# Handing an attention stage over to a routed expert stage inside its last slots, on one core

## The chip, the core and the metric
The program runs on 1 core of one Trainium2 chip. The metric is device time in microseconds (us) of the whole program; lower is better. "Profiled execution" is one such run of which a trace was kept; its span is the time from the first to the last instruction.

## The reference, cut to what matters
Input x is 8 batches x 512 tokens x 128 values; 16 heads of 64; 8 experts with 352 hidden values, each token goes to its best 2.

```python
mod = (silu(c) @ wmod).reshape(8, 6, 1, 128)          # sa, ca, ga, sb, cb, gb per batch
h = layernorm(x) * (1 + ca) + sa
x = x + ga * attention(h, Wq, Wk, Wv, Wo, rel_bias)   # relative position bias, softmax over 512 keys
h = layernorm(x) * (1 + cb) + sb
scores = h @ Wg.T;  topk_scores, topk_idx = top_k(scores, 2)
y = (silu(h W1[e]) * (h W2[e])) W3[e]                 # for each expert e
out = sum over the 2 chosen experts of score * y
x = x + gb * out
```

## The kernel before
**Two blocks.** `attention` ends in one `nc.Block` (from L323), `experts` is another (first instruction of it in the trace on L1517). A block's end is a meeting point: no engine starts the next one until all five have finished, and SP and POOL finish only when the transfers that they wait for have landed. The order of the instructions of each engine is written by hand; engines meet only at semaphores.

**Attention.** For each batch b there are 8 slots, one for a pair of heads (`slot(b, p)` on each engine). PE forms scores for the row maxima (`maxima_scores`, L1158) and the transposed scores (`scores_a` L1207, `scores_b` L1219), DVE adds the near bias (`near_bias`, L920) and finds maxima (L909), ACT exponentiates into `probs` (L746), POOL adds the four key tiles of `probs` (L590, L595) so that PE can form the denominators with a matrix of minus ones (`denominators`, L1256). PE multiplies with the values (`weighted_values`, L1236). The inverse of a denominator is a logarithm and an exponential on ACT (L758, L762), a residue on POOL (`inverse_residue`, L579), and a refinement and the scaling of the outputs on DVE (L927, L936). The outputs of pair p-1 are finished in slot p; those of the last pair of the last batch after the last slot. Then comes the output projection (L1359), the gate and the residual (L945, L952) and the statistics of the next layer norm (L956).

**Routing.** Rows of batch r (its normalised tokens with score and destination, 130 words) are routed during batch r+1's slots: scores, best two, one-hot, ranks by triangular matmul (`ranks`, L1190), `find_slots` (L641 to L649) and 8 indirect transfers on POOL (`send`, L658) that put the rows into `rows_dram`, sorted by expert: 2 of these follow slot 7, the other 6 go in the next batch's slots, and for r = 6 after everything else of POOL. Batch 7 has no batch behind it: `experts` routes it at its start, with normalisation, transpose, scores, choice and ranks (L1655 to L1713, L1773 to L1792), and 8 sends (L1527). At the same place `experts` loads the expert weights (8 + 3 transfers, L1473, L1476), splits w1 and w2 into a high part (ACT, L1551) and a low part (DVE, L1670), computes the table of the first 49 tiles (`early_tiles`, `tile_table`), and loads rows.

**Tile loop.** 71 tiles of 128 rows. The first 49 (EARLY) are full tiles of batches 0 to 6, the other 22 (LATE) take the rest and batch 7. SP loads a tile's rows into a ring of 8 (L1492); PE transposes them (L1805), forms two products of three passes (L1816 to L1818), transposes the hidden tile (L1825) and multiplies with w3 (L1834); ACT and DVE split the rows (L1567, L1722), apply SiLU (L1573) and the product (L1730) and copy the hidden tile (L1737); ACT scales the result (L1578) and POOL scatters it to `y_dram` with an indirect transfer (L1537). Hidden transposes alternate between two PSUM banks. DVE computes the table of the late tiles in one piece in iteration 3 (`late_tiles`, L1641 on). After row load 8, SP loads x1 (8 transfers) and the gates; before row load 49 it sends 8 rows of padding (L1485), one by one with a register load each, and waits for them.

**End.** When all 71 results have landed, SP loads the pairs of results (`load_pairs`, L1501, 512 KB each, four buffers) and DVE does three operations for each batch (L1757, L1760, L1764); SP stores each batch (L1510).

Of the kernel before, what the change touches and what calls it, by code (L numbers as in the profile page):

```python
# [14 lines left out]
F32 = mybir.dt.float32  # L15
# [6 lines left out]
P = 128  # L22
# [20 lines left out]
ROUTE_W = 2 * NE + MAXT + 1 + NE * NE + 2 * TILES  # L43
# [12 lines left out]
def shape_constants():  # L56
# [21 lines left out]
    for kt in range(NT):  # L78
# [3 lines left out]
                            np.tril(np.ones((NE, NE))).ravel(), np.arange(TILES), np.arange(TILES) * P])  # L82
# [24 lines left out]

def build(nc, x, wq, wk, wv, wo, rel_bias, wg, w1, w2, w3, cT, wmod, onehot, pick, ident, flip,
# [10 lines left out]
    with ExitStack() as whole:  # L119
        def keep(name, shape, dt=F32):  # L120
            return whole.enter_context(nc.sbuf_tensor(name, shape, dt))

        modT = keep("modT", [P, 6, B])
        stats2 = keep("stats2", [P, NT, 6])
        eye = keep("eye", [P, P])
        wg_sb = keep("wg_sb", [P, NE])
        tri_sb = keep("tri_sb", [P, P], BF16)
        ones = keep("ones", [P, P], BF16)
        lead_sb = keep("lead_sb", [P, 2 * NE])
        dest_sb = keep("dest_sb", [P, B, NT, 2], U32)  # L130
        ext = keep("ext", [P, NT, 2, ROW])
        x_out = keep("x_out", [P, NT, D])
        taken = keep("taken", [P, 2, NT + 1, NE], BF16)
        r_sent = [whole.enter_context(nc.semaphore(f"r_sent_{j}")) for j in range(2 * NT)]
        ps = whole.enter_context(nc.psum_tensor("ps", [P, 8, 512], F32))
        attention(nc, ps, x, wq, wk, wv, wo, rel_bias, cT, wmod, onehot, pick, ident, flip, wg, tri, route, dest,
                  x1_dram, line_dram, line_bf_dram, far_dram, gate_dram, rows_dram, modT, stats2, eye,
                  wg_sb, tri_sb, ones, lead_sb, dest_sb, ext, x_out, taken, r_sent)
        experts(nc, ps, w1, w2, w3, route, pads, x1_dram, gate_dram, rows_dram, y_dram, modT, stats2, eye,
                wg_sb, tri_sb, ones, lead_sb, dest_sb, ext, x_out, taken, r_sent, out)  # L140


def attention(nc, ps, x, wq, wk, wv, wo, rel_bias, cT, wmod, onehot, pick, ident, flip, wg, tri, route, dest,
              x1_dram, line_dram, line_bf_dram, far_dram, gate_dram, rows_dram, modT, stats2, eye,
              wg_sb, tri_sb, ones, lead_sb, dest_sb, ext, x_out, taken, r_sent):
    with ExitStack() as ctx:
# [7 lines left out]
        wqk_h = sb("wqk_h", [P, 2, H * DK], F32R)  # L154
        wqk_l = sb("wqk_l", [P, 2, H * DK], F32R)
        wv_h = sb("wv_h", [P, H * DK], F32R)
        wv_l = sb("wv_l", [P, H * DK], F32R)
        wo_sb = sb("wo_sb", [P, NP, D])
        bias_qk = sb("bias_qk", [P, H, T1W], BF16)
        bias_kq = sb("bias_kq", [P, H, BANDW])  # L160
        probs = sb("probs", [P, 2, 2, NT, S])
        v_sb = sb("v_sb", [P, NT, H * DK])
        h_hi = sb("h_hi", [P, S], F32R)
        h_lo = sb("h_lo", [P, S], F32R)
        h_tmp = sb("h_tmp", [P, S])
# [8 lines left out]
        k_bf = sb("k_bf", [P, 2, S], BF16)  # L174
        q_bf = sb("q_bf", [P, 2, S], BF16)
        row_max = sb("row_max", [P, NT, DK + NT])
# [6 lines left out]
        x_in = sb("x_in", [P, NT, D])  # L183
        xn = sb("xn", [P, NT, D])
# [3 lines left out]
        small = sb("small", [P, 8, B])  # L188
        g_attn = sb("g_attn", [P, B, D])
        mv2 = sb("mv2", [P, NT, 2])  # L190
        root = sb("root", [P, NT])
        root_t = sb("root_t", [P, NT])
        nmr2 = sb("nmr2", [P, NT])
        score = sb("score", [P, NT, NE])
        best = sb("best", [P, NT, 8])
        best_at = sb("best_at", [P, NT, 8], U32)
        best_f = sb("best_f", [P, NT, 2])
        chosen = sb("chosen", [P, NT, 2, NE])
        place = sb("place", [P, NT, NE])
        chosen_place = sb("chosen_place", [P, NT, 2, NE])  # L200
        slot_f = sb("slot_f", [P, NT, 2])
        slot_at = sb("slot_at", [P, NT, 2], U32)
# [34 lines left out]
        r_stats = sem("r_stats"); r_aggr = sem("r_aggr"); r_log = sem("r_log"); r_root = sem("r_root")  # L237
        r_chain = sem("r_chain"); r_norm = sem("r_norm"); r_refined = sem("r_refined"); r_xt = sem("r_xt"); r_mod = sem("r_mod")
        r_gate = sem("r_gate"); r_score = sem("r_score"); r_best = sem("r_best"); r_top = sem("r_top"); r_taken = sem("r_taken")
        r_back = sem("r_back"); r_ext = sem("r_ext"); r_rank = sem("r_rank"); r_place = sem("r_place")  # L240
        ext_free = sem("ext_free"); ext_ready = sem("ext_ready"); r_found = sem("r_found")
# [11 lines left out]
        def stream_sem(name, per_batch):  # L253
            s = sem(name)
            counted.append((s, per_batch))
            return s
# [35 lines left out]
        wo_mm = stream_sem("wo_mm", 1)  # L292
# [14 lines left out]
        def others(h):  # L307
            return slice(DK * (1 - h), DK * (1 - h) + DK)

        def at(b, per_batch, c):  # L310

            return (b + 1) * per_batch + c

# [1558 lines left out]
```

## Time and profile before
| | us |
|---|---|
| median of 3 runs (lowest, highest) | 1277.56 (1275.4, 1279.25) |
| profiled execution, its own time | 1278.58 |
| its span | 1276.7 |
| busy in the span: PE, DVE, ACT, POOL | 1146.6, 931.5, 730.8, 745.0 |
| last attention matmuls of a slot end | 1031.7 |
| `experts` block starts | 1056.5 |
| first product of tile 0 | 1078.4 |
| last scatter of a result issued | 1250.9 |

How to read it: a timeline row gives the start and the length of an instruction (or of a run of them) in us from the span's start, its engine, line, what it writes and reads, and in brackets how long the engine had been idle and what ended that. DMA rows on SPq are the issues, not the transfers. "x4" counts matmul passes, of which an f32 matmul needs more than one.

### The profile page before, as it was taken

To read this page: it belongs to the slowest core of one execution; us is meant where nothing else is said; L and a number is where in the kernel's file an instruction comes from. 1 tells how busy PE (TensorE), PEld (TensorE's weight loads), DVE (VectorE), ACT (ScalarE), POOL (GpSimd) and SP (SyncE) were. 2 spreads that over 40 slices of the span, in tenths; PEclk is the share of its full clock that TensorE was granted. 3 is DMA by queue.
4 is the path that set the end of the run, shared out by engine and by line. 5 is a ranking of instruction groups with operands and counts; after the bars stand their busy time and mean duration, and the time that the engine had idled before them with its cause. 6 is when DMAs were issued, how large, how long until landed. Compare 5 with 4: busy or idle time off the path is not lost. (4 is left out here: it accounts for less than half of the span.)

```text
span 1276.7 us, 20170 instructions
## 1 busy us (share of the span) xinstructions
PE 1146.6 (90%) x5620; PEld 651.8 (51%) x5620; DVE 931.5 (73%) x2539; ACT 730.8 (57%) x1209; POOL 745.0 (58%) x596
## 2 busy tenths in 40 slices
PE   4779999999999999999999999999999973899791
PEld 1345445444644464445445544644464343899791
DVE  5566886788588858986896789588858836566365
ACT  4526666576576757665667566576756623344340
POOL 0014765567586757685767667686757763344241
PEclk9679999999999999999999999999999985999896
DMA  7724554545365446563654545365436405422226
GB/s 195 248 67 102 132 130 102 118 111 132 81 152 130 108 96 136 116 146 87 137 122 113 124 110 128 86 145 135 110 90 142 102 19 196 127 64 64 59 60 208
DMA packets 111859, 150.98 MB, mean 118 GB/s; under 512 B 16652, under 2 KB 55964, under 8 KB 111672
## 3 DMA queue, kind: packets, MB, share of 16 engines
q1 hardware_dynamic: 107432, 140.78, 46.5%
q0 software_dynamic: 4320, 8.92, 2.1%
q8 instruction: 49, 0.80, 0.3%
q14 instruction: 58, 0.48, 0.1%
HBM read 34.86 MB, written 15.08 MB: 39 GB/s over the span
## 5 line engine op out<-in xcount | busy, mean ns | idle before, releaser
L590 POOL TENSOR_TENSOR half_sum<-probs 128x1024 f32<-128x1024 f32 x128 | 303.8, 2374 | 207.1 <-ACT probs L746 199.4
L909 DVE CUSTOM_DVE_ANT_0 ps<-ps,bias_qk 128x512 f32<-128x512 f32 x512 | 344.4, 714 | 69.4 <-PE ps L1158 65.7
L746 ACT ACTIVATE probs<-ps 128x1024 f32<-128x1024 f32 x256 | 257.3, 1022 | 51.2 <-DVE ps L920 50.8
L1236 PE MATMUL ps<-probs,v_sb 128*64 128x512 f32 x1024 | 264.1, 617 | 3.9 <-DVE o_sb L936 3.9
L920 DVE TENSOR_TENSOR ps<-ps,bias_kq 128x218 f32<-128x218 f32 (+1 forms) x512 | 197.9, 437 | 75.4 <-PE ps L1219 75.2
L595 POOL TENSOR_TENSOR key_sum<-half_sum 128x512 f32<-128x512 f32 x128 | 186.0, 1453 | 51.7 <-PE ps L1256 42.2
L1207 PE MATMUL ps<-qa,kab 128*128 128x512 f32 x512 | 169.8, 433 | 23.6 <-ACT probs L746 19.0
L1219 PE MATMUL ps<-qb,kab 128*128 128x512 f32 x512 | 154.2, 403 | 0.0
L1537 POOL DMA_INDIRECT y_dram<-y_sb,rows x71 | 68.2, 960 | 101.2 <-ACT y_sb L1578 101.2
L1158 PEld LDWEIGHTS ps<-k_bf,q_bf 64*128 64x128 bf16 x512 | 24.6, 93 | 183.8 <-DVE row_max L909 118.6
L752 ACT ACTIVATE sums<-ps 128x512 f32<-128x512 f32 x64 | 38.3, 598 | 137.3 <-PE ps L1256 137.3
L579 POOL TENSOR_TENSOR residue<-sums,inv_sum 128x512 f32<-128x512 f32 x64 | 81.9, 1279 | 58.1 <-ACT inv_sum L762 58.0
L1207 PEld LDWEIGHTS ps<-qa,kab 128*128 128x128 f32 x512 | 82.2, 190 | 61.6 <-ACT probs L746 40.6
L768 ACT ACTIVATE qb<-ps 4x512 fp32r<-4x512 f32 x128 | 75.4, 589 | 64.7 <-PE ps L1144 62.1
L1236 PEld LDWEIGHTS ps<-probs,v_sb 128*64 128x64 f32 x1024 | 57.5, 136 | 103.1 <-issue 103.1
L1219 PEld LDWEIGHTS ps<-qb,kab 128*128 128x128 f32 x512 | 93.7, 189 | 31.8 <-issue 12.5
L1158 PE MATMUL ps<-k_bf,q_bf 64*128 64x512 bf16 x512 | 100.5, 389 | 6.3 <-DVE row_max L909 6.3
L1737 DVE COPY hidT<-ps 128x384 f32<-128x384 f32 x71 | 39.6, 557 | 44.6 <-PE ps L1825 39.1
L909 DVE DVE_READ_ACCUMULATOR2_ANT row_max<- 128x1 f32 x512 | 72.1, 141 | 0.0
L724 ACT ACTIVATE q_hi<-ps 128x512 fp32r<-128x512 f32 x64 | 38.3, 598 | 57.9 <-PE ps L1135 57.9
L1256 PE MATMUL ps<-key_sum,minus_ones 128*64 128x512 f32 x256 | 69.0, 616 | 2.7 <-ACT score L788 2.7
L1578 ACT ACTIVATE y_sb<-ps,rows 128x128 f32<-128x128 f32 x71 | 26.1, 368 | 75.5 <-PE ps L1834 75.5
(231 smaller groups left out, 1950.6 us busy)
## 6 DMA issues: line engine op xcount, KB each, us to landing
kab<-k_hi SPq DMA_DIRECT2D x128, 256.0 KB, 4.0
qa<-q_hi SPq DMA_DIRECT2D x256, 128.0 KB, 3.1
kab<-k_lo SPq DMA_DIRECT2D x128, 128.0 KB, 3.6
qb<-q_lo SPq DMA_DIRECT2D x128, 128.0 KB
rows<-rows_dram SPq DMA_DIRECT2D x71, 65.0 KB, 1.9
x_in<-x SPq DMA_DIRECT2D x16, 256.0 KB, 3.3
y_in<-y_dram SPq DMA_DIRECT2D x8, 512.0 KB, 5.1
bias_qk<-line_bf_dram SPq DMA_DIRECT2D x1, 3584.0 KB, 14.8
```

What stands on the lines that cost most here:

```text
L579: nc.gpsimd.tensor_tensor(residue[:, :], sums[:, :], inv_sum[:, :], ALU.mult).then_inc(residue_ready, 1)
L590: nc.gpsimd.tensor_tensor(half_sum[:, :], pr[:, 0:2, :].rearrange("p t s -> p (t s)"), pr[:, 2:4, :].rearrange("p t s -> p (t s)"), ALU.ad ...
L595: nc.gpsimd.tensor_tensor(key_sum[:, h, :], half_sum[:, 0:S], half_sum[:, S:], ALU.add).then_inc(keys_summed, 1)
L746: nc.scalar.activation(probs[:, p % 2, h, kt:kt + 2, :], ST[:, kt:kt + 2, :], ACT.Exp).then_inc(p_ready, 1)
L768: nc.scalar.activation(qb[o:o + NT, p % 2, h, :], MX[o:o + NT, 0, :], ACT.Copy).then_inc(m_placed, 1)
L909: nc.vector.tensor_tensor_reduce(out=MX[:, i % 2, :], in0=MX[:, i % 2, :], in1=bias_qk[:, (2 * p + h) % H, off:off + S], scale=1.0, scalar ...
L920: ins = nc.vector.tensor_tensor(ST[:, kt, lo:hi], ST[:, kt, lo:hi], bias_kq[:, 2 * p + h, off:off + hi - lo], ALU.add)
L1158: nc.tensor.matmul(MX[:, h, :], q_bf[rows(h), p % 2, t * P:(t + 1) * P], k_bf[rows(h), p % 2, :], start=True, stop=True).then_inc(mx_mm, 1)
L1207: nc.tensor.matmul(ST[:, kt, :], kab[:, p % 2, h, 0, kt * P:(kt + 1) * P], qa[:, p % 2, h, :], start=True, stop=False)
L1219: ins = nc.tensor.matmul(ST[:, kt, :], kab[:, p % 2, h, 1, kt * P:(kt + 1) * P], qb[:, p % 2, h, :], start=False, stop=True)
L1236: ins = nc.tensor.matmul(PV[rows(h), :], v_sb[:, kt, n * DK:(n + 1) * DK], probs[:, p % 2, h, kt, :], start=kt == 0, stop=kt == NT - 1)
L1256: ins = nc.tensor.matmul(MISC[rows(h), :], minus_ones[:, :], key_sum[:, h, :], start=True, stop=True)
```

## The change
Weights, rows ring, routing buffers and their semaphores are now created once for both blocks, at addresses that attention buffers have given up (w1/w2 over the projection weights, their high parts over `bias_qk`, w3 over `bias_kq`, the ring over `k_bf`/`q_bf`). In the last slot of the last batch and after it, `attention` loads and splits the weights, computes the first tile table, sends all 8 groups of batch 6, and loads the first 8 tiles' rows. POOL leaves the last pair's key sums out: PE forms its denominators from `probs` itself and DVE its residue. `residual` of the last batch moves to the start of `experts`. Batch 7 is routed inside the tile loop in pieces; the late table is 5 pieces with 16 segments in place of 8; the hidden transpose has one PSUM bank; the pair loads of batches 0 to 6 are issued before the last results are out, DVE finishes 3 batches within the last three iterations, and the stores are issued by ACT.

```diff
 # attention, SP, after the last slot
-                store_x1(B - 1)
-                sp.wait_ge(x1_stored, at(B, 16, 0))
+                sp.wait_ge(kq_mm, at(B - 1, 2 * NP, 2 * NP))
+                sp.wait_ge(v_mm, at(B - 1, 2 * NT, 2 * NT))
+                for j in range(NSLICE):
+                    for i, w in enumerate((w1, w2)):
+                        sp.dma_start(k.w12_raw[:, i, j * SL:(j + 1) * SL], w[:, j * SL:(j + 1) * SL]
+                                     ).then_inc(k.in_w12[j], 16)
+                sp.wait_ge(r_back, B - 1)
+                sp.dma_start(k.consts, route[0:1, 2 * NE:]).then_inc(k.in_consts, 16)
+                sp.dma_start(rows_dram[NE * REGION:], pads[NE * P:]).then_inc(k.padded, 16)
+                sp.wait_ge(banded, at(B - 1, 4 * NP, 4 * NP))
+                for c, (r0, n) in enumerate(HCH):
+                    sp.dma_start(k.w3_sb[0:n, c, :, :], w3[r0:r0 + n]).then_inc(k.in_w3, 16)
+                sp.wait_ge(k.table_ready, 1)
+                sp.wait_ge(mx_mm, at(B - 1, 8 * NP, 8 * NP))
+                for j in range(2 * NT):
+                    sp.wait_ge(r_sent[j], 16 * (B - 1))
+                for i in range(RING):
+                    first = sp.value_load(k.off_i[0:1, i:i + 1], min_val=0, max_val=NROWS - P)
+                    sp.dma_start(k.rows[:, i, :], rows_dram[bass.ds(first, P)]).then_inc(k.rows_in[i], 16)
 # attention, POOL
+                        if (b, p) == (B - 1, NP - 1):
+                            continue
...
-                        send(b - 1, (0, 1))
+                        send(b - 1, (0, 1) if b < B - 1 else range(2 * NT))
...
-                inverse_residue(B - 1, NP - 1)
-                send(B - 2, (2, 3, 4, 5, 6, 7))
 # attention, ACT: high_weights(0) in the last slot between exponentials 1 and copy_sums, then
-                copy_sums(B - 1, NP - 1)
-                log_sums(B - 1, NP - 1)
+                high_weights(1)
+                high_weights(2)
+                act.wait_ge(sum_mm, at(B - 1, NP, NP))
+                act.wait_ge(inv_refined, at(B - 1, NP, NP - 1))
+                nc.scalar.activation(inv_sum[:, :], MISC, ACT.Ln, scale=-1.0).then_inc(log_ready, 1)
                 inverse_sums(B - 1, NP - 1)
+                high_weights(3)
 # attention, DVE: count_tiles() before near_bias 2 of the last slot, order_tiles() after it, then
+                early_table()
+                low_weights(0)
+                low_weights(1)
+                dve.wait_ge(inv_ready, at(B - 1, NP, NP))
+                nc.vector.tensor_tensor(residue[:, :], MISC, inv_sum[:, :], ALU.mult).then_inc(residue_ready, 1)
                 refine_inverse(B - 1, NP - 1)
                 scale_outputs(B - 1, NP - 1)
-                gate_attention(B - 1, ST[:, :, 0:D])
-                residual(B - 1)
+                low_weights(2)
+                low_weights(3)
 # attention, PE
+                pe.wait_ge(p_ready, at(B - 1, 4 * NP, 4 * NP))
+                pe.wait_ge(sums_copied, at(B - 1, NP, NP - 1))
+                for kt in range(NT):
+                    for h in range(2):
+                        ins = nc.tensor.matmul(MISC[rows(h), :], minus_ones[:, :], probs[:, (NP - 1) % 2, h, kt, :],
+                                               start=kt == 0, stop=kt == NT - 1)
+                ins.then_inc(sum_mm, 1)
                 for kt in range(NT):
                     weighted_values(B - 1, NP - 1, kt)
-                denominators(B - 1, NP - 1, False)
 # experts
+        PAIRS = ((0, 1), (2, 3), (4, 5, 6), (7,))
+        ROWT, ATT, HIDT, YB = 4, 5, 6, 7
+        R_TURN, R_GATE, R_BACK, R_RANK = 3, 5, 7, 10
+        R_BEST, R_HOT, R_TAKE, R_PLACE = 7, 8, 9, 12
+        R_FIND, R_SEND, R_TABLE = 10, 11, 14
+        PADS, LOADS = 28, 10
+        EARLY_OUT = 3
 # experts, SP
+                for i in range(RING, TILES):
+                    if PADS <= i < PADS + NE:
+                        e = i - PADS
+                        if e == 0:
+                            sp.wait_ge(pads_ready, 1)
+                        first = sp.value_load(k.pad_i[0:1, e:e + 1], min_val=0, max_val=NE * REGION - P)
+                        sp.dma_start(rows_dram[bass.ds(first, P)], pads[e * P:(e + 1) * P]).then_inc(k.padded, 16)
...
+                    if LOADS <= i < LOADS + 2 * L and (i - LOADS) % 2 == 0:   # x1 of batch (i - LOADS) / 2
...
+                for j in range(len(PAIRS) - 1):
+                    for b in PAIRS[j]:
+                        load_pairs(b, j)
                 for j in range(RING):
                     sp.wait_ge(y_sent[j], 16 * len(range(j, TILES, RING)))
+                load_pairs(L, len(PAIRS) - 1)
 # experts, POOL: normalises batch 7 (4 tensor_scalar), then
                 for i in range(TILES):
+                    if R_SEND <= i < R_SEND + 2 * NT:
+                        send(i - R_SEND)
                     pool.wait_ge(y_ready, i + 1)
 # experts, DVE
+                residual()
                 low_rows(0)
                 for i in range(TILES + 1):
-                    if i == 3:
-                        late_tiles()
...
+                    if i == 0:
+                        refine_root()
...                       # best_experts 7, one_hot 8, take 9, places 12, late table 14 to 18
+                    if i == TILES - EARLY_OUT:
+                        dve.wait_ge(in_gate, 16)
+                        dve.wait_ge(in_x1, 16 * L)
+                    if TILES - EARLY_OUT <= i < TILES:
+                        finish(i - (TILES - EARLY_OUT))
+                for b in range(EARLY_OUT, B):
+                    finish(b)
 # experts, PE: routed_turn 3 (4 transposes), routed_gate 5 (4 small products), routed_back 7 (4 transposes),
 # routed_ranks 10; ACT: routed_root before the loop, routed_tokens 3, routed_scores 5, routed_rows 7 (2 copies)
                 def turn_hidden(i):
                     pe.wait_ge(hid_ready, i + 1)
-                    if i >= 2:
-                        pe.wait_ge(hid_t_ready, i - 1)
+                    if i >= 1:
+                        pe.wait_ge(hid_t_ready, i)
```

## Rows read from the trace of the kernel before

**Rows 1.** Windows: busy us and instructions of each engine, PEclk, DMA share, GB/s
```profile
1056.50:1077.00 20.50, 4.45 (x23) 3.48 (x24) 17.23 (x62) 6.87 (x8) 5.44 (x6) 0.50 0.85 279
1110.00:1160.00 50.00, 50.00 (x382) 49.07 (x381) 30.18 (x71) 23.58 (x71) 23.01 (x24) 1.00 0.23 63
```
**Rows 2.** Timeline of PE, end of attention
```profile
1028.95 2.79 PE L1236 MATMUL ps<-probs,v_sb 128*64 128x512 f32 x12
1035.68 6.33 PE L1236 MATMUL ps<-probs,v_sb 128*64 128x512 f32 x16 [3.94 <-DVE o_sb L936]
1042.80 7.41 PE L1359 MATMUL ps<-wo_sb,o_sb 128*128 128x128 f32 x64
```
**Rows 3.** Timeline of DVE, the same stretch
```profile
1032.00 2.81 DVE L927 SCALAR_TENSOR_TENSOR residue<-residue,inv_sum 128x512 f32<-128x512 f32 x1 [2.17 <-POOL residue L579]
...
1050.25 0.69 DVE L945 TENSOR_TENSOR x_out<-ps,g_attn 128x512 f32<-128x512 f32 x1 [2.63 <-PE ps L1359]
...
1051.70 0.87 DVE L956 BATCH_NORM_STATS2 stats<-x_out 128x6 f32<-128x128 f32 x4
```
**Rows 4.** Timeline of POOL, from `find_slots` to the next block
```profile
1035.89 0.32 POOL L641 TENSOR_TENSOR chosen_place<-chosen,place 128x64 f32<-128x64 f32 x1
...
1038.01 1.05 POOL L658 DMA_INDIRECT rows_dram<-ext,slot_at  x1 [0.65 <-POOL slot_at L649]
...
1053.12 0.95 POOL L658 DMA_INDIRECT rows_dram<-ext,slot_at  x1 [0.30 <-DMA rows_dram<-ext,slot_at]
1056.47 0.10 POOL L1517 MEMSET eps<- 128x1 f32 x1 [2.39 <-POOLq L323]
```
**Rows 5.** Timeline of SP's issues: row loads 1 to 3 and 7 to 8, the padding
```profile
1067.05 2.60 SPq L1492 DMA_DIRECT2D rows<-rows_dram  x3
...
1073.71 1.44 SPq L1492 DMA_DIRECT2D rows<-rows_dram  x2
...
1181.40 10.00 SPq L1485 DMA_DIRECT2D rows_dram<-pads  x8
```
**Rows 6.** Timeline, DVE then POOL: weight split beside the first send
```profile
1070.43 6.22 DVE L1670 TENSOR_TENSOR w_l<-w_raw,w_h 128x1408 fp32r<-128x1408 f32 x4
...
1070.80 2.10 POOL L1527 DMA_INDIRECT rows_dram<-ext,f_slot_at  x1 [14.14 <-DVE f_slot_at L1713]
```
**Rows 7.** Timeline of PE: start of products of tile 0, row transposes
```profile
1078.36 0.65 PE L1816 MATMUL ps<-w_h,h_hi 128*128 x1
...
1089.70 0.30 PE L1805 MATMUL ps<-eye,rows 128*128 128x128 f32 x1 [2.37 <-DVE h_lo L1722]
...
1101.34 0.33 PE L1805 MATMUL ps<-eye,rows 128*128 128x128 f32 x1 [2.89 <-DMA rows<-rows_dram]
...
1195.68 0.48 PE L1805 MATMUL ps<-eye,rows 128*128 128x128 f32 x1 [8.24 <-DMA rows<-rows_dram]
...
1199.71 0.42 PE L1805 MATMUL ps<-eye,rows 128*128 128x128 f32 x1
...
1202.62 0.27 PE L1805 MATMUL ps<-eye,rows 128*128 128x128 f32 x1
...
1242.54 0.27 PE L1805 MATMUL ps<-eye,rows 128*128 128x128 f32 x1
```
**Rows 8.** Timeline of DVE: first and last operation of the late table
```profile
1085.24 0.41 DVE L1641 TENSOR_TENSOR over<-count,route_sb 1x264 f32<-1x264 f32 x1
...
1089.20 0.16 DVE L1618 TENSOR_SCALAR exp_i<-exp_f 1x22 int32<-1x22 f32 x1
```
**Rows 9.** Timeline of all engines: the end
```profile
1250.94 0.96 POOL L1537 DMA_INDIRECT y_dram<-y_sb,rows  x1 [0.62 <-ACT y_sb L1578]
1253.32 2.04 SPq L1501 DMA_DIRECT2D y_in<-y_dram  x4
1257.49 0.69 DVE L1757 TENSOR_TENSOR summed<-y_in 128x512 f32<-128x512 f32 x1 [9.12 <-DMA y_in<-y_dram]
...
1273.32 0.69 DVE L1764 TENSOR_TENSOR x<-x,summed 128x512 f32<-128x512 f32 x1
```

More of the change, by code:

```diff
@@ L133, in build @@
[L133 to L145, printed above, removed]
+        def sem(name):
+            return whole.enter_context(nc.semaphore(name))
@@ new lines, in build @@
+        with ExitStack() as second:
+            k.w12_raw = second.enter_context(nc.sbuf_tensor("w12_raw", [P, 2, NE * HF], F32))
+        k.w12_l = keep("w12_l", [P, 2, NE * HF], F32R)
+        keep("qkv_rest", [P, 6 * H * DK - 2 * NE * HF])
+        k.w12_h = keep("w12_h", [P, 2, NE * HF], F32R)
+        keep("bias_rest", [P, H * T1W // 2 - 2 * NE * HF])
+        k.w3_sb = keep("w3_sb", [P, NC, NE, D])
+        keep("near_rest", [P, H * BANDW - NC * NE * D])
+        k.rows = keep("rows", [P, RING, ROW])
@@ new lines, in build @@
+        k.tokens = keep("tokens", [P, 3 * S])
+        k.numbers = keep("numbers", [P, NT * (DK + NT)])
+        k.ps = whole.enter_context(nc.psum_tensor("ps", [P, 8, 512], F32))
+        scratch = k.tokens[0:1, :]
+        k.consts = scratch[:, 0:CONSTS]
+        k.over = scratch[:, CONSTS:CONSTS + NE * (MAXT + 1)].rearrange("p (e l) -> p e l", e=NE)
+        a = CONSTS + NE * (MAXT + 1)
+        k.past = scratch[:, a:a + EARLY * NE]
+        a += EARLY * NE
+        k.exp_f, k.off_f, k.off_at = (scratch[:, a + i * EARLY:a + (i + 1) * EARLY] for i in range(3))
@@ new lines, in build @@
+        numbers = k.numbers[0:1, :]
+        k.exp_i, k.off_i = (numbers[:, i * TILES:(i + 1) * TILES].bitcast(I32) for i in range(2))
+        a = 2 * TILES
+        k.pad_i = numbers[:, a:a + NE].bitcast(I32)
+        k.count, k.full, k.upto6, k.done, k.upto7 = (numbers[:, a + (i + 1) * NE:a + (i + 2) * NE] for i in range(5))
+        a += 6 * NE
+        k.left, k.ends, k.gap = (numbers[:, a + 2 * i * NE:a + 2 * (i + 1) * NE] for i in range(3))
+        k.first = numbers[:, a + 6 * NE:a + 8 * NE + 1]
@@ L1029, in slot @@
                         residual(b - 1)
+                    if final:
+                        count_tiles()
                     near_bias(b, p, 2)
+                    if final:
+                        order_tiles()
                     if ahead:
@@ L1196, in ranks, with count_rows @@
                                      start=False, stop=True).then_inc(r_rank, 1)
+                def count_rows():
+                    nc.tensor.matmul(MISC[:, NT * NE:NT * NE + NE], ones[:, :], taken[:, 1, NT, :], start=True, stop=True)
                 def scores_a(b, p, u):
@@ L1361, in _, with experts @@
                 ins.then_inc(wo_mm, 1)
-def experts(nc, ps, w1, w2, w3, route, pads, x1_dram, gate_dram, rows_dram, y_dram, modT, stats2, eye,
-            wg_sb, tri_sb, ones, lead_sb, dest_sb, ext, x_out, taken, r_sent, out):
+def experts(nc, k, pads, x1_dram, gate_dram, rows_dram, y_dram, out):
+    ps, modT, ext, x_out, xn, taken = k.ps, k.modT, k.ext, k.x_out, k.xn, k.taken
+    r_sent, y_rows = k.r_sent, k.rows
     with ExitStack() as ctx:
@@ L1766, in _ @@
             @block.tensor
             def _(pe):
-                par = (B - 1) % 2
-                nc.tensor.matmul(ps[:, 6, 0:NE], ones[:, :], taken[:, par, NT, :], start=True,
-                                 stop=True).then_inc(count_mm, 1)
-                pe.wait_ge(xn_ready, 1)
-                for t in range(NT):
-                    ins = nc.tensor.transpose(ps[:, 0, t * P:(t + 1) * P], xn[:, t, :], eye[:, :])
-                ins.then_inc(xt_mm, 1)
-                pe.wait_ge(ht_ready, 1)
```

750 lines of the change are left out of this document (415 added, 335 removed).

## The prediction
> **What bounds the kernel now.** I first read the page's slices: PE is at nine tenths or more nearly everywhere, except near slice 33 and in the last three slices. The change touches only what lies behind 1031.7 us, so next I asked for windows by stage [rows 1]. The reader is to see three kinds of stretch: the routing stage of 20.5 us with PE busy 4.45 us at half clock; a tile loop in which PE is busy 50.00 of 50 us at clock 1.00, DVE 30.18 and POOL 23.01, so that PE is the bound there; and pieces where PE waits. The timelines of each engine then give the chain through these pieces. The chain of waits on the page blames POOL's scatters of y for 5% of the span, but POOL is busy less than half of the loop; it merely comes behind PE and ACT in each tile.
>
> PE's tile period in steady state is (1242.54 - 1202.62)/19 = 2.10 us [rows 7]. From the first product to the transpose of tile 70 there are 69 periods, 144.9 us, but 164.2 us passed: 19.3 us are stalls and what they cost afterwards. Three waits make 13.5 of it: 2.37 behind the late table on DVE, 2.89 for a row load queued behind the loads of x1, 8.24 for the row load behind the padding [rows 7]. The rest is mostly work at half clock after each wait: 4.03 us instead of 2.10 (1195.68 to 1199.71) for the tile after the long one [rows 7]. I keep 0.7 us of the 19.3 for the cold start of the loop and count 18.6 as stalls.
>
> **The last slot.** DVE gets count_tiles (4 operations on one partition, of 0.41 us each like the first of [rows 8], with the chain some 1.8 us) and order_tiles (about 1.9), ACT one weight slice (1.4). DVE and ACT wait for scores there for longer than that, so I take 0.1 us; uncovered it would be 3.7. The 8 + 5 new transfers of SP are issued behind the last pair's placements, when SP has nothing else to do: 0, at worst 1 us of slower placements.
>
> **The end of attention.** Today PE stops for 3.94 us because the scaling of pair 6 is late (the refinement beside POOL's half_sum takes 2.81 us), then runs the last 16 value passes in 6.33 us, where 12 passes before the stop took 2.79 [rows 2, 3]. With the key sums gone, PE goes straight into 16 denominator passes at 0.23 = 3.7 us, then 16 value passes 3.7, then the projection 7.4 [rows 2]: 1031.75 + 14.8 = 1046.6, against 1050.2. This gain of 3.6 us is not the block's end, though, as SP is later. POOL ends the residue of pair 6 at 1032.0, when DVE takes it [rows 3], needs 2.12 us to its first send (1038.01 - 1035.89) [rows 4], so first send 1034.1. A send repeats after 1.26 us alone; beside the weight split the first took 2.10 instead of 0.96 [rows 4, 6]; the split and the table now lie beside nearly all 8. I take 1.5 us each (between 1.26 and 2.4): the eighth starts at 1044.6. A scatter lands and releases SP 2.4 us after its start (1250.94 to 1253.32) [rows 9]: 1047.0. SP then loads 8 rows of tiles, each with a register load; today 8 take from 1067.05 to 1074.8, 1.11 us apart, the first about 1.0 us after its table is ready [rows 5]. So 1047.0 + 1.0 + 7 x 1.11 + 0.3 = 1056.1. The meeting of the engines costs (1056.47 - 1053.12) - 2.4 = 0.95 us [rows 4]. The new block starts at 1057.1, **0.6 us later than now**: the whole of attention's gain is covered by SP's queue. With sends at 1.26 it would be 1055.4, at 2.4 (all eight) 1063.4.
>
> A rule bears on that 1.5. The Trainium skill (Advanced Engine Details and Errata, VectorE Performance Modes) says that VectorE's second SBUF port is shared with GpSimd, so that two-port VectorE instructions and GpSimd instructions block each other. The trace agrees in kind [rows 3, 6]; by the rule pushed to its end every send here would pay like the first, which is the 2.4 end above.
>
> **The start of the tile loop.** Gone: everything between 1056.5 and 1078.36, 21.9 us. In its place stand the residual on DVE, 2.32 us for three steps (1050.25 to 1052.57) [rows 3], the aggregation and the split of the first rows, 0.8: first product at 1057.1 + 3.1 = 1060.2, **18.2 us earlier**. Weights, table, first rows are in place by then. PE has idled some 10 us and starts at half clock as today.
>
> **Inside the loop, removed.** The late table in one piece, the x1 loads in a row and the padding before load 49: all 18.6 us, if SP keeps up. With padding an SP iteration takes 1.11 + 1.25 (10.00 us for 8 [rows 5]) = 2.4 us against a period of 2.10, for 8 tiles: 2.1 us behind, with about 3 us between a row's landing and its use. So it fits.
>
> **Inside the loop, added.** PE: two times four transposes at 0.13 to 0.15 = 1.1, four small products in 8 passes 0.9, ranks 0.3: 2.3 us, all on the path. DVE: about 11 us in ten pieces of 0.8 to 1.5 us. The late table shows what a piece costs: 4.1 us of DVE work made PE wait 2.37 [rows 7, 8], so about 1.6 us of a delay is free, and DVE has 2.10 - 1.27 = 0.83 us of idle time in each tile to catch up [rows 1]. Walking the pieces through (1.1, 1.4, 0.85 in tiles 7 to 9; 1.15 in 12; 1.0, 1.2, 1.2, 0.95, 1.55 in 14 to 18) leaves 1.8 us uncovered, taken a little high; bounds 0 and 11. ACT: 3 us, in its 1.1 us a tile of idle time: 0. POOL: a send and a scatter need 2.5 us against 2.10, 3.5 us behind after 8, and a row load 8 tiles on waits for a scatter; 3.5 against some 3 us of lead: 1.0 us (bounds 0 and 10). The hidden transpose in one bank waits for a copy that ended about 1 us earlier: 0; if DVE is late this wait shows too, inside the 1.8. Sum 5.1 us.
>
> So the transpose of tile 70 moves from 1242.54 by -18.2 - 18.6 + 5.1 = -31.7 to 1210.8 us.
>
> **The end.** Call that transpose T. Today the last scatter starts at T + 8.4 and the program ends at T + 34.2: 2.4 us of landing, 4.1 for the first pair load, then 8 x 2.06 us of DVE, 2.7 us of the last store [rows 9]. Now pair loads 0 to 6 are issued from about T - 4. DVE finishes batches 0 to 2 in the last three iterations: 3 x 2.06 us, and the first waits for its two loads, till about T + 1.8 (1 MB after 4.1 us for the first half). Followed through, this makes the last product's row split late by 2 us, the following ones too, and puts the last scatter at T + 12.8, 4.4 us later than now. Behind it 2.4 + 4.1 give pair 7 at T + 19.3. DVE meanwhile does batches 3 to 6, free at T + 19.6; batch 7 takes it to T + 21.7 and the last store to **T + 24.4**. Saved 9.8 us. Bounds: with late loads (7 x 512 KB) T + 29; with no wait for the first T + 23.
>
> **Sum.** -18.2 - 18.6 + 5.1 - 9.8 = -41.5: span 1276.7 - 41.5 = 1235.2; the profiled execution's own time is 1.9 over its span, so 1237.1 us. That execution was 1.0 us above the median shown, which is inside their spread; I forecast 1237.
>
> **The rivals.**
> 1. The added work is not covered. Each piece on DVE, semaphore-chained, delays the split of the next rows, and PE pays 11 instead of 1.8, with 2 more of the late finishes: 1237 + 11 = 1248. For it: the late table's wait; against it: DVE's 0.83 us a tile.
> 2. The padding stall stays, moved: SP reaches load 49 late, or padding and rows queue on the same transfers. 18.6 would be 7.5: 1248. For it: SP would be over its period for 8 tiles; against: 13 tiles follow in which to recover. This is also the case that the change doesn't do what it says.
> 3. The handover is shorter: sends at 1.26 us, batches finished without waits: 1237 - 1.7 - 1.4 - 1.8 = 1232.
> 4. Slower. The loop leaves full clock. After a wait of 8.24 us tile 49 took 4.03 us instead of 2.10, at half clock. If the many short waits of the pieces made PE fall to 1.2 GHz and it stayed there, each tile would cost 1.93 more; from 21 tiles on that eats the 41.5, and with all 71 the time is 1237 + 137 = 1374. Against: after each of the three waits clock and period recovered within two or three tiles, although each tile has a short wait and four transposes.
>
> **How the numbers follow.** Forecast 0.58, rival 1 0.16, rival 2 0.09, rival 3 0.14, rival 4 0.03. Range 1227 to 1252: below, rival 3 with the weight split costing nothing and no DVE stall; above, rivals 1 and 2 with the sends at 2.4 left partly out. A measurement of this kernel tells 0.3% (3.8 us) from no change. Only rival 4 reaches there, from some 19 cold tiles on: faster 0.96, same 0.01, slower 0.03.
>
> **What would show it.** Right: the experts block starts at 1055 to 1059, with SP as the last to arrive; first product near 1060; no wait of PE over 2 us between tiles 5 and 66; the transpose of tile 70 near 1211; last scatter some 13 us behind it; end 11 to 12 us after the last scatter. Wrong: a block start beyond 1062 (sends), a gap at tile 49 (rival 2), periods over 3 us in tiles 8 to 19 (rival 1), PEclk of 0.5 to 0.7 in the loop's slices (rival 4), or a wait of DVE for y_in of more than 3 us in the last iterations.

## The result and the profile after

The changed kernel takes 1243.16 us (median of 4 runs, 1241.91 to 1245.14) against 1278.4 for the kernel before on the same chip: ratio 0.9733, 95% interval 0.9708 to 0.9757, so 35 us or 2.7% faster. The forecast was 1237, 6 us too low, inside the range of 1227 to 1252. The profiled execution lies 2 us above the median: span 1243.3, own time 1245.14. All steps below are read from it.

Where the time came from, in the trace's own places (T is the row transpose of tile 70):

| | before | forecast | after |
|---|---|---|---|
| experts block starts | 1056.47 | 1057.1 | 1058.83 |
| first product | 1078.36 | 1060.2 | 1062.04 |
| T | 1242.54 | 1210.8 | 1216.88 |
| last scatter of y | T + 8.4 | T + 12.8 | T + 13.3 |
| end | T + 34.2 | T + 24.4 | T + 26.4 |

First the page after: busy us and share of each engine, and the granted clock in 40 slices.

```profile
PE 1146.6 (92%) x5632; PEld 650.1 (52%) x5632; DVE 928.6 (75%) x2543; ACT 731.2 (59%) x1210; POOL 739.4 (59%) x594
PEclk9779999999999999999999999999999998899996
```

No slice that lies in the tile loop fell to 5 or 6 tenths (the 6 at the end is the tail), so rival 4 had nothing to act on. Windows of the kernel after come next, one over the sends, one over the late part of the loop; their columns are those of [rows 1].

```profile
1104.00:1120.00 16.00, 14.19 (x95) 13.51 (x93) 8.77 (x25) 5.67 (x16) 10.40 (x11) 0.89 0.47 125
1146.00:1205.00 59.00, 59.00 (x451) 58.00 (x450) 35.91 (x85) 28.12 (x85) 26.84 (x28) 1.00 0.23 65
```

From tile 37 on PE is busy all of the time at clock 1.00, as in the second window of [rows 1]; the 8.24 us wait of [rows 7] is gone from it. In the window over the sends PE loses 1.8 us and POOL is busy 10.4 of 16 us, where it has 23 of 50 in the steady state. The timeline of PE after shows the same by tile. The projection's start answers to the third row of [rows 2], the others to [rows 7]:

```profile
1038.95 7.41 PE L1530 MATMUL ps<-wo_sb,o_sb 128*128 128x128 f32 x64
...
1059.01 0.45 PE L1937 MATMUL ps<-eye,rows 128*128 128x128 f32 x1 [12.65 <-PEq L384]
...
1061.92 0.45 PE L1937 MATMUL ps<-eye,rows 128*128 128x128 f32 x1 [2.46 <-DVE f_h_lo L1862]
1062.04 0.66 PE L1948 MATMUL ps<-w_h,f_h_hi 128*128 x1
...
1071.74 0.27 PE L1937 MATMUL ps<-eye,rows 128*128 128x128 f32 x1
...
1103.09 0.29 PE L1937 MATMUL ps<-eye,rows 128*128 128x128 f32 x1
...
1113.98 0.33 PE L1937 MATMUL ps<-eye,rows 128*128 128x128 f32 x1 [1.76 <-DMA rows<-rows_dram]
...
1122.00 0.27 PE L1937 MATMUL ps<-eye,rows 128*128 128x128 f32 x1
...
1132.81 0.33 PE L1937 MATMUL ps<-eye,rows 128*128 128x128 f32 x1
...
1147.42 0.27 PE L1937 MATMUL ps<-eye,rows 128*128 128x128 f32 x1
...
1216.88 0.27 PE L1937 MATMUL ps<-eye,rows 128*128 128x128 f32 x1
```

Of the rows with L1937, the first belongs to tile 0, then tiles 1, 5, 19, 23, 26, 31, 37 and 70. PE ended attention at 1038.95 + 7.41 = 1046.36 (forecast 1046.6) and then stood idle for 12.65 us. The stretches at 2.10 us a tile give the loop's loss: tiles 1 to 5 took 9.82 (1.4 over), 5 to 19 took 31.35 (1.95 over), 19 to 26 took 18.91 (4.2 over), 26 to 31 took 10.81 (0.3 over), 31 to 37 took 14.61 (2.0 over), 37 to 70 took 69.46 (0.2 over). In all 154.96 us for the 69 periods from tile 1 to tile 70, 10.1 over, against 19.3 before.

The timeline of POOL after, around `find_slots` (to [rows 4]): first send, the two slowest, the eighth, and the new block's first operation.

```profile
1034.85 1.05 POOL L743 DMA_INDIRECT rows_dram<-ext,slot_at  x1 [0.52 <-POOL slot_at L734]
1036.21 2.35 POOL L743 DMA_INDIRECT rows_dram<-ext,slot_at  x1 [0.30 <-issue]
...
1041.71 1.96 POOL L743 DMA_INDIRECT rows_dram<-ext,slot_at  x1 [0.30 <-issue]
...
1046.77 0.96 POOL L743 DMA_INDIRECT rows_dram<-ext,slot_at  x1 [0.30 <-DMA rows_dram<-ext,slot_at]
1058.83 0.15 POOL L1630 MEMSET hidden<- 128x64 f32 x1 [11.10 <-POOLq L384]
```

Seven sends from start to start took 1.70 us each, not 1.5, mostly because of the 2.35 and the 1.96. SP's timeline after shows what then fills the time to 1058.83; it begins 3.40 us behind the start of the eighth send, as forecast (2.4 + 1.0).

```profile
1050.17 8.10 SPq L651 DMA_DIRECT2D rows<-rows_dram  x8
```

Last the end, all engines, to [rows 9]:

```profile
1218.82 0.69 DVE L1885 TENSOR_TENSOR summed<-y_in 128x512 f32<-128x512 f32 x1 [1.42 <-DMA y_in<-y_dram]
...
1225.96 1.28 POOL L1655 DMA_INDIRECT y_dram<-y_sb,rows  x1 [4.90 <-ACT y_sb L1676]
...
1230.16 1.00 POOL L1655 DMA_INDIRECT y_dram<-y_sb,rows  x1 [1.65 <-ACT y_sb L1676]
...
1233.94 0.36 SPq L1617 DMA_DIRECT2D y_in<-y_dram  x1
...
1238.44 0.69 DVE L1885 TENSOR_TENSOR summed<-y_in 128x512 f32<-128x512 f32 x1 [2.56 <-DMA y_in<-y_dram]
```

DVE starts the first batch at T + 1.9 (forecast 1.8), and the last scatter comes at T + 13.3. The load of batch 7's pairs is issued 3.8 us behind that scatter, where it was 2.4 in [rows 9], and DVE waits 2.56 us for it: this is the tail's 2.0 us over the forecast.

### The profile page after: what moved, and what is told of

Its sections match the earlier page's. It is cut to its first block and busy times, and to the rows that moved or that the text cites. A ratio compares the mean times of both kernels' runs of the same rounds, so it can differ in the third digit from the quotient of the medians.

```text
span 1243.3 us, 20205 instructions
## 1 busy us (share of the span) xinstructions
PE 1146.6 (92%) x5632; PEld 650.1 (52%) x5632; DVE 928.6 (75%) x2543; ACT 731.2 (59%) x1210; POOL 739.4 (59%) x594
## 5 line engine op out<-in xcount | busy, mean ns | idle before, releaser
L675 POOL TENSOR_TENSOR half_sum<-probs 128x1024 f32<-128x1024 f32 x126 | 299.1, 2374 | 204.4 <-ACT probs L829 196.7
L1396 PE MATMUL ps<-probs,v_sb 128*64 128x512 f32 x1024 | 261.4, 611 | 0.0
L680 POOL TENSOR_TENSOR key_sum<-half_sum 128x512 f32<-128x512 f32 x126 | 183.1, 1453 | 51.5 <-PE ps L1416 42.1
L743 POOL DMA_INDIRECT rows_dram<-ext,slot_at x56 | 58.0, 1036 | 17.2 <-issue 11.0
```

The lines of the kernel that those rows point to most:

```text
L675: nc.gpsimd.tensor_tensor(half_sum[:, :], pr[:, 0:2, :].rearrange("p t s -> p (t s)"), pr[:, 2:4, :].rearrange("p t s -> p (t s)"), ALU.ad ...
L680: nc.gpsimd.tensor_tensor(key_sum[:, h, :], half_sum[:, 0:S], half_sum[:, S:], ALU.add).then_inc(keys_summed, 1)
L1396: ins = nc.tensor.matmul(PV[rows(h), :], v_sb[:, kt, n * DK:(n + 1) * DK], probs[:, p % 2, h, kt, :], start=kt == 0, stop=kt == NT - 1)
```

## Experiments

All diffs are against the changed kernel. The place of the block's start shifts by several us between executions with what comes before (POOL's last residue begins anywhere from 1028.97 to 1035.38), so I measure the handover from that residue's start, R, and the loop from tile to tile. In the changed kernel R is 1030.99 and the block starts at R + 27.84.

**e0_changed_again**: no edit.

> The changed kernel once more, as the measure for the others of this group: 1243 us, within 2.

Measured: 1244.41 us, ratio 0.9716 (0.9691 to 0.9741). Tiles 19 to 26 took 16.73 us, not 18.91, tiles 31 to 37 14.37, tail 26.4. So the stall of 4.2 us in one execution is partly chance. Over the seven executions here that have the sends and loads of x1 unaltered in their places, tiles 19 to 26 took 16.26 to 18.91, 17.1 on average: 2.4 over. The tail varies too: in the nine executions with three early batches it took 25.4 to 27.5, 26.4 on average.

**e1_sends_apart**: one send every second tile.

```diff
-                    if R_SEND <= i < R_SEND + 2 * NT:
-                        send(i - R_SEND)
+                    if R_SEND <= i < R_SEND + 4 * NT and (i - R_SEND) % 2 == 0:
+                        send((i - R_SEND) // 2)
```

> Batch 7's eight sends go before every second scatter in place of every one. Theory (POOL's queue is 3.5 us late after eight pairs, and the row loads of tiles 19 to 26 wait for its scatters): a tile with a send costs POOL 2.5 us, two tiles 3.8 against 4.2, so the queue is never late; the transposes of tiles 20 to 25, now 16.8 us for six periods, come at 2.1 each, 12.6; the program is 4 us faster, 1239. Rival (the loads of x1 and of the gates, at the same tiles on SP, hold the rows up): the stall stays within 1 us, 1243.

**e2_x1_late**: SP's loads of x1 and the gates begin at iteration 40 instead of 10, away from the sends.

```diff
-        PADS, LOADS = 28, 10
+        PADS, LOADS = 28, 40
```

> The loads of x1 and the gates begin at row load 40 in place of 10, the sends stay. Theory of POOL's queue: the stall at tiles 20 to 25 stays at 4 us less what SP saves, 0 to 1; 1242 to 1243. Rival (x1 and gate loads hold the rows up): it is gone, 1239.

Measured: 1242.03 (ratio 0.9677 to 0.9723) and 1242.01 us (0.9679 to 0.9725), neither to be told from e0 by time. PE's timelines, of e1, then of e2, tiles 19 and 26:

```profile
1107.22 0.29 PE L1937 MATMUL ps<-eye,rows 128*128 128x128 f32 x1
...
1122.62 0.28 PE L1937 MATMUL ps<-eye,rows 128*128 128x128 f32 x1
```

```profile
1102.87 0.28 PE L1937 MATMUL ps<-eye,rows 128*128 128x128 f32 x1
...
1118.30 0.28 PE L1937 MATMUL ps<-eye,rows 128*128 128x128 f32 x1
```

15.40 and 15.43 us, both 1.7 below the mean of 17.1 and below each of the seven, and neither kernel has the 1.76 us wait. Theory (POOL alone) and rival (SP alone) each took their edit to be the only one that helps. Both edits help, and either alone is enough: the stall needs the sends and the loads of x1 together, and some 0.7 us stays in e1 and in e2. POOL is over its period (a send and a scatter, 2.5 us against 2.10). SP is not: loads of x1 stand behind every second row load, and two row loads and a load of x1 keep it busy for at most 2.7 us of 4.2. Between 1080 and 1120 in the changed kernel SP waited 13 times, 16.2 us in all, for a scatter to land. The 1.76 us wait at tile 23 shows what was late (POOL's scatter of tile 15, then SP's two row loads, of which the first is tile 23's):

```profile
1106.39 0.95 POOL L1655 DMA_INDIRECT y_dram<-y_sb,rows  x1 [0.30 <-issue]
...
1110.34 1.49 SPq L1606 DMA_DIRECT2D rows<-rows_dram  x2
```

The row load came 3.95 us behind the scatter's start, where it is 2.4 at [rows 9], and PE used the rows at 1113.98, 3.64 us behind that, where landing takes 1.9 in the median. A load of x1 (256 KB) had been issued at 1106.71. So transfers were slow beside it, while the sends had already used up the lead; that the data of x1 slowed them is likely but not shown, as e2 moves its issues and its data at once.

**e3_front_one**: SP loads only tile 0's rows in the attention block; the other seven open the new block.

```diff
-                for i in range(RING):
+                for i in range(1):
...
-                for i in range(RING, TILES):
+                for i in range(1, TILES):
...
-                    sp.wait_ge(y_sent[i % RING], 16 * (i // RING))
+                    if i >= RING:
+                        sp.wait_ge(y_sent[i % RING], 16 * (i // RING))
```

> Attention loads the rows of tile 0 alone; SP loads tiles 1 to 7 at the start of the expert block. Theory (SP's eight loads, 8.1 us from 1050.2 to 1058.3, are what ends the attention block): the block ends 7 x 1.11 = 7.8 us earlier, at 1051 in place of 1058.9, nothing else is late, 1236. Rival (the low halves of the weights, the drain of the sends, or the meeting of the engines itself end the block): under 2 us of it, 1241 or more.

Measured: 1235.3 us, ratio 0.966 (0.9634 to 0.9686), 9 us below e0 and outside its interval. Timeline of POOL of e3: residue, last send, block start.

```profile
1030.91 1.27 POOL L662 TENSOR_TENSOR residue<-sums,inv_sum 128x512 f32<-128x512 f32 x1 [6.99 <-ACT inv_sum L845]
...
1046.69 0.96 POOL L743 DMA_INDIRECT rows_dram<-ext,slot_at  x1 [0.30 <-DMA rows_dram<-ext,slot_at]
1051.16 0.15 POOL L1631 MEMSET hidden<- 128x64 f32 x1 [3.51 <-POOLq L384]
```

The last send has not moved; the block starts at R + 20.25 instead of 27.84, 7.6 us earlier. So seven row loads at 1.1 us stood on the path, and nothing behind them needed them so early. The residual, PE and DVE were not the limit. This is the step "covered by SP's queue" shown by its removal.

**e4_pads_together**: the eight paddings in one run right ahead of load 49, as before the change.

```diff
-                    if PADS <= i < PADS + NE:
-                        e = i - PADS
+                    for e in range(NE if i == EARLY else 0):
```

> The eight padding transfers go back to one place, before row load 49, as in the kernel before; all else stays changed. Theory: they account for 11.1 of the 18.6 us of stalls removed; put together, the wait at tile 49 is back (8 to 9 us and 2 to 3 of half clock), and the 2.3 us that they cost at tiles 32 to 36 go: 1243 + 11.1 - 2.3 = 1252. Rival (the late table ready earlier or the sends done earlier removed it): under 3 us, 1246 or less.

Measured: 1252.46 us, ratio 0.9816 (0.9783 to 0.985). SP's and PE's timelines of e4: the paddings, then the row transposes of tiles 48, 49 and 52.

```profile
1162.87 10.08 SPq L1597 DMA_DIRECT2D rows_dram<-pads  x8
```

```profile
1165.81 0.27 PE L1936 MATMUL ps<-eye,rows 128*128 128x128 f32 x1
...
1177.38 0.48 PE L1936 MATMUL ps<-eye,rows 128*128 128x128 f32 x1 [9.33 <-DMA rows<-rows_dram]
...
1185.89 0.28 PE L1936 MATMUL ps<-eye,rows 128*128 128x128 f32 x1
```

The wait is back with 9.33 us. Tiles 48 to 52 took 20.08 us against 8.42 in the changed kernel: 11.7 us, 11.1 expected from before. The median is 9.3 us above the changed kernel's: the stall less what single paddings cost at tiles 26 to 37 (2.6 us, e7). So spreading the paddings, and not something else in the change, removed the stall of [rows 7].

**e5_no_early_out**: no batch is finished inside the loop.

```diff
-        EARLY_OUT = 3
+        EARLY_OUT = 0
```

> DVE finishes no batch inside the tile loop; all eight come behind it. Theory: the last scatter starts at T + 8.4 in place of T + 13.3 (T: the transpose of tile 70), pair 7 lands 8 us behind it at T + 16.6, but DVE is free only at T + 6.5 + 7 x 2.06 = T + 21 for batch 7: end at T + 26, against T + 26.4: no change, 1243, within 1. Rival (batches inside the loop are what pays): 3 x 2.06 = 6.2 us slower, 1249.

Measured: 1243.31 us, ratio 0.9738 (0.9713 to 0.9764). Timeline of POOL, then DVE of e5, T = 1216.00:

```profile
1224.38 0.95 POOL L1655 DMA_INDIRECT y_dram<-y_sb,rows  x1 [0.42 <-issue]
```

```profile
1237.54 0.69 DVE L1892 TENSOR_TENSOR x_out<-x_out,summed 128x512 f32<-128x512 f32 x1
```

The last scatter is back at T + 8.4 and the end comes at T + 25.0, 1.4 us earlier than with three early batches (26.4). The medians don't show it (1243.31 against 1243.16). DVE now runs its 8 batches without a gap. The three finishes inside the loop moved 6.2 us of DVE work forward, but in the changed kernel PE waited 2.19 us for a row split and 1.12 for a hidden copy behind them, the last scatter came 4.9 us later, and the load of batch 7's pairs has to wait for it.

**e6_split_late**: the weight split goes from beside the sends to the front of the next block.

```diff
-                low_weights(0)
-                low_weights(1)
...
-                low_weights(2)
-                low_weights(3)
...
+                for j in range(NSLICE):
+                    cols = slice(j * SL, (j + 1) * SL)
+                    nc.vector.tensor_tensor(k.w12_l[:, :, cols], k.w12_raw[:, :, cols],
+                                            k.w12_h[:, :, cols].bitcast(F32), ALU.subtract).then_inc(k.w_lo, 1)
```

> DVE forms the low halves of the weights (4 operations, 6.3 us) at the start of the expert block in place of attention's end, so that POOL's eight sends lie beside nothing of it. Theory (the sends are slow because DVE's split is beside them): they repeat after 1.26 to 1.3 us, the eighth starts at 1034.9 + 9.0 = 1043.9 in place of 1046.8, the block starts at 1056; the split then costs 6.3: 1243 - 2.9 + 6.3 = 1246. Rival (the sends wait for their descriptors or landings): they stay at 1.7 us, block start 1058.9, 1249.

Measured: 1245.58 us, ratio 0.9756 (0.9735 to 0.9777). POOL's timeline of e6, R = 1029.83: first, second and eighth send, block start.

```profile
1033.69 1.05 POOL L743 DMA_INDIRECT rows_dram<-ext,slot_at  x1 [0.52 <-POOL slot_at L734]
1035.04 0.97 POOL L743 DMA_INDIRECT rows_dram<-ext,slot_at  x1 [0.30 <-issue]
...
1042.64 0.96 POOL L743 DMA_INDIRECT rows_dram<-ext,slot_at  x1 [0.30 <-issue]
1054.68 0.15 POOL L1626 MEMSET hidden<- 128x64 f32 x1 [11.09 <-POOLq L384]
```

All sends take 0.96 or 0.97 us, the first apart, and repeat after 1.26; the block starts at R + 24.85, 3.0 us earlier. What is won there is paid again: DVE's split takes 6.2 us at the front of the new block, and PE waits 8.60 us for the first rows instead of 2.46.

**e7_pads_apart**: one padding every second tile.

```diff
-                    if PADS <= i < PADS + NE:
-                        e = i - PADS
+                    if PADS <= i < PADS + 2 * NE and (i - PADS) % 2 == 0:
+                        e = (i - PADS) // 2
```

> Padding at every second row load, 28 to 42, in place of 28 to 35. Theory (with padding SP needs 2.5 us in a tile period of 2.1 and is late after eight): the 2.3 us lost at tiles 32 to 36 go, 1241. Rival (the padding's data in the DMA engines hold the rows up): they stay, spread over more tiles, 1243.

Measured: 1242.77 us, ratio 0.9735 (0.9714 to 0.9757); the time can't tell it from the changed kernel. PE's timeline of e7, tiles 31 and 37:

```profile
1130.97 0.27 PE L1937 MATMUL ps<-eye,rows 128*128 128x128 f32 x1
...
1143.63 0.28 PE L1937 MATMUL ps<-eye,rows 128*128 128x128 f32 x1
```

12.66 us for 6 periods of 2.10. With one padding per tile the seven other executions took 13.22 to 14.61, 14.1 on average, and e4, with no padding there, 12.59. The theory looked at these tiles only. From tile 26 on it is more: tiles 26 to 37 took 25.36 to 26.38, 25.8 on average, in the same seven, and 23.15 in e7 and 23.18 in e4. Padding one per tile costs 2.6 us.

**e8_three**: e1, e3 and e7 together. **e9_three_end**: e8 with `EARLY_OUT = 0`.

> Three of the single edits together: one row load in attention, the sends at every second scatter, the padding at every second row load. Theory: three separate queues, so the gains add: block start 20.3 us behind POOL's last residue in place of 27.8 (7.6), tiles 19 to 26 in 15.4 in place of 17.1 (1.7), tiles 31 to 37 in 12.6 in place of 14.1 (1.5): 10.8 us less, 1243.5 - 10.8 = 1232.5. Rival (each gap takes up what another gives back, as the DMA engines or SP are the common bound): 7 to 8 us less, 1236.

> The same, and DVE finishes no batch inside the tile loop. Theory: from the transpose of tile 70 to the end 25.0 us in place of 26.4, as measured with that edit alone (25.0), 1.4 us less than the three together: 1231. Rival (that difference was chance, the two ends are worth the same): equal within 0.5.

Measured: 1233.26 us, ratio 0.9658 (0.9639 to 0.9678), and 1229.3, ratio 0.9638 (0.9618 to 0.9657). Both add up in the traces: e8 has the block at R + 20.2, tiles 19 to 26 in 15.25 and 31 to 37 in 12.65; e9 the same, with the tail at 24.95 instead of 26.4. Timeline of POOL of e9, the last row the last scatter, at T + 8.3:

```profile
1030.50 1.28 POOL L662 TENSOR_TENSOR residue<-sums,inv_sum 128x512 f32<-128x512 f32 x1 [7.00 <-ACT inv_sum L845]
...
1050.57 0.15 POOL L1631 MEMSET hidden<- 128x64 f32 x1 [3.34 <-POOLq L384]
...
1210.57 0.96 POOL L1656 DMA_INDIRECT y_dram<-y_sb,rows  x1 [0.42 <-issue]
```

The intervals of e8 and e9 overlap, so the tail's 1.4 us is seen in the traces and not proved by the times. e9 beats the changed kernel by 14 us by the medians, by 12 by the ratios to the kernel before.

**e10_split_waits**: e9, and the second half of the split waits for the first six sends, to keep it off them.

```diff
+                dve.wait_ge(r_sent[5], 16 * (B - 1))
                 low_weights(2)
```

> The same as the one before, and DVE's last two slices of the weight split wait for the sixth send's landing, so that they lie behind the sends. Theory: the 2.35 us send (beside the first slice) stays, the 1.95 us one goes; the eighth send starts 1.2 us earlier, the split ends at about the time at which SP has loaded the first rows: block start 1.2 us earlier, 1230. Rival: the split, 3.2 us late, ends the block: no gain or a loss of up to 1.

Measured: 1229.75 us, ratio 0.9634 (0.9617 to 0.9652), the same as e9. Timelines of e10, POOL's eighth send and block start, then DVE's split:

```profile
1043.47 2.38 POOL L743 DMA_INDIRECT rows_dram<-ext,slot_at  x1 [0.30 <-DMA rows_dram<-ext,slot_at]
1049.18 0.15 POOL L1632 MEMSET hidden<- 128x64 f32 x1 [3.33 <-POOLq L384]
```

```profile
1043.39 3.16 DVE L1151 TENSOR_TENSOR w_l<-w_raw,w_h 128x1408 fp32r<-128x1408 f32 x2 [4.12 <-DMA rows_dram<-ext,slot_at]
```

R is 1028.97: the block starts at R + 20.21, as in e9 (20.07). The eighth send did start 1.3 us earlier from R, but the split started 0.08 us before it and it took 2.38 us instead of 0.95; tile 0's row load came 4.82 us behind it instead of 3.40. The slow send was moved to the last place, not removed. The rival's time came true, but not its reason: the split was over at 1046.55, 2.6 us before the block started, and what took the gain was the slow eighth send and SP's load behind it.

**e11_tail_pieces**: e10, with batch 0's addition and gating put singly into the last two iterations.

```diff
+                    if i == TILES - 2:
...
+                        finish(0, (0,))
+                    if i == TILES - 1:
+                        finish(0, (1,))
+                finish(0, (2,))
+                for b in range(1, B):
```

> The same as the one before, and the first two of batch 0's three operations stand singly behind the last two hidden products in the loop. Theory: an operation of 0.69 us fits into DVE's idle 0.8 us of a tile, so PE doesn't wait, and DVE's 16.5 us behind the loop, which set the end, are 1.4 us shorter: 1229. Rival (pair 0 has not landed by then and DVE waits for it): the last scatter is late by 1 to 2 us, no gain.

Measured: 1228.94 us, ratio 0.9638 (0.9615 to 0.9662). Timeline of e11, T = 1201.90: DVE's two single pieces, the last scatter, DVE's end.

```profile
1204.44 0.68 DVE L1888 TENSOR_TENSOR summed<-y_in 128x512 f32<-128x512 f32 x1
...
1206.40 0.68 DVE L1892 TENSOR_TENSOR summed<-summed,g_ffn 128x512 f32<-128x512 f32 x1
...
1210.25 0.96 POOL L1657 DMA_INDIRECT y_dram<-y_sb,rows  x1 [0.54 <-ACT y_sb L1678]
...
1222.00 0.69 DVE L1897 TENSOR_TENSOR x_out<-x_out,summed 128x512 f32<-128x512 f32 x1
```

The last scatter stays at T + 8.35 and the end comes at T + 23.5, 1.5 us before e9's and e10's. In the trace the theory holds; the medians of e9, e10 and e11 lie within 0.8 us, so the times don't show it. e9 to e11 are one result: 1229 us, 3.6% below the kernel before.

## Why the prediction was right

The sign and the path were right: SP's queue bounded the handover, the three long waits went, and the loop and the tail came out shorter by about what was forecast. The miss in the span is 8.1 us, 1243.3 against 1235.2, and lies in the sizes of single terms. The misses partly cancel, one of them by luck: a price of 1.8 us for DVE's pieces that cost nothing.

**Handover.** Forecast 0.6 us later than before and bound by SP's eight row loads; it came 2.4 later, and e3 shows SP's seven loads to be 7.6 us of it. The miss of 1.7 is the sends (1.70 us each, not 1.5: +1.4), `find_slots` (2.63 us from its first product to the first send, not 2.12: +0.5), R (+0.3 in this execution), and a cheaper meeting of the engines (0.56 us, not 0.95: -0.4). The interaction behind the sends' term was rightly named and is shown by e6; I took it for a steady tax on all, and it falls on the four sends of eight that start beside a slice of the split, most of it on two. The bound of 2.4 for all eight could have been ruled out from the trace of before: beside its four slices the sends took 2.10, 1.21, 1.23 and 1.23 us. PE's own part (1046.36 against 1046.6) and the step from block start to first product (3.2 against 3.1) were right.

**The removed waits.** All three went. e4 proves the padding's 11.7 us; the waits for the late table and for the x1 loads are gone from the trace, but no run puts them back. I wrote that paddings one per tile fit; they left 2.0 us at tiles 31 to 37 here, and 2.6 from tile 26 on by e7. The step that failed is "2.1 us behind, with about 3 us between a row's landing and its use". Both sizes were off. Such rows have some 3 us later in the loop, but the first row with a padding ahead of it landed 1.6 us before its use, in the wake of the stall beside the sends. And its row load and the seven behind it were 2.59 us apart on average, not 2.4, so SP lost 3.4 us; it waited for no scatter there. Rival 2 in its strong form (the wait moved to tile 49) is false: tiles 48 to 52 took 8.42.

**The added work.** PE's 2.3 us is in the trace: 1.95 in tiles 5 to 19 and 0.45 in tiles 1 to 5. The stretch of tiles 5 to 19 holds the first seven of the nine DVE pieces that the prediction lists and nothing is over for them, so the 1.8 us that I took for DVE was too much and rival 1 is false. POOL's sends were taken at 1.0 and cost 4.2 here, 2.4 on average. The step that failed is "3.5 against some 3 us of lead": it took the lead as untouched by anything else, and e1 and e2 show that the stall is one of the sends and the loads of x1 together. The loop's first four periods cost 1.4 over, 0.45 of it PE's added work; I had kept 0.7 for the cold start.

**The end.** T + 26.4 against T + 24.4. The last scatter (13.3 against 12.8) was well placed, with the price of three early finishes in it, but I took the last pair's load over from [rows 9] at 2.4 + 4.1 us behind that scatter, and it took 8.3. Output stores now run beside it; the earlier pair loads don't, as they were issued by 1218.79 and none took over 9.1 us to land. I saw that the early finishes cost a later last scatter, and did not ask whether they pay: by the traces of e5, and of e9 against e8, they lose 1.4 us.

**Rival 3** did not come about here: sends at 1.26 came only with the split moved (e6), and the end came earlier only with the batches left out of the loop (e5). **Rival 4** is false; the clock was 0.89 in the window with the 1.76 us wait and 1.00 behind it.

The misses, by size: sends beside loads of x1 3.2 (1.4 on average), tail 2.0, paddings 2.0, handover 1.7 and 0.1 to the first product, cold start and small pieces 0.7, PE's own work 0.1, given back 1.8 by DVE. They add to 8.0.

## What to carry to other kernels

Before work is drawn forward over a barrier, count what the slowest queue issues ahead of that barrier and let only the first item stand there: e3's edit gained more than any other, and its price, 1.11 us a load, was in the trace of before. Lead can be spent once: the sends and the paddings were each priced against the same 3 us between a row's landing and its use, and the loads of x1 at nothing, though they overlap or follow each other. Count the lead that is left where the next piece of work begins; moving one piece away, or spreading it to every second iteration, took most of each stall. Finishing three results inside the last iterations, 2.06 us each beside 0.83 us of idle time, lost 1.4 us; in e11 two single pieces of 0.69 us gained 1.5, in the trace.

## What the runs showed of the hardware

An indirect DMA of 128 rows on POOL takes 0.96 us and repeats after 1.26 when DVE leaves it alone (e6, seven of seven). DVE's subtraction of 128x1408 f32, one slice of the split, holds it up in a regular way. Timeline of DVE after, the first and the third slice:

```profile
1036.10 1.62 DVE L1151 TENSOR_TENSOR w_l<-w_raw,w_h 128x1408 fp32r<-128x1408 f32 x1
...
1041.22 1.61 DVE L1151 TENSOR_TENSOR w_l<-w_raw,w_h 128x1408 fp32r<-128x1408 f32 x1
```

The send at 1036.21 ended at 1038.56, 0.84 us behind the end of the first slice, and the send at 1041.71 at 1043.67, 0.84 behind the end of the third. It is so for every send that starts while a slice runs: in the 13 executions here with both, the kernel before among them, all 50 such sends ended 0.83 to 0.85 us behind that slice's end, and so took 1.21 to 2.38 us, the longer the more of the slice was left. The send behaves as if it were held until the slice ends. The rule that the prediction weighed (the Trainium skill, Advanced Engine Details and Errata, VectorE Performance Modes) says that two-port VectorE instructions and GpSimd instructions block each other. The traces agree that they block, and do so for an operation that the table of the same section lists with no two-port mode, a tensor_tensor. Only sends that start beside a slice pay, four of eight here, so 1.70 us is the mean and not 2.4.

A load that SP issues behind a scatter's landing came 2.4 us after the scatter's start in a quiet queue [rows 9], and 3.8 in the changed kernel, 3.1 in e9 and 4.5 in e5 and e11. Stores of the output were on their way in all four, and in all but the changed kernel the last of the earlier loads of y too. That these are the cause wasn't tested.
